# Pair products of a DLRM tower packed into four layer-1 chunks by small DMAs, with the last tile's late vectors kept apart

### What is the reference?

```python
# dense: 512 x 128 f32; ids: 512 x 26; 26 tables of 1000 to 125000 rows x 128 f32
e = stack([tbl_f[ids[:, f]] for f in range(26)], axis=1)
combined = concatenate([dense[:, None, :], e], axis=1)          # 512 x 27 x 128
interactions = einsum('bfd,bgd->bfg', combined, combined)
iu, ju = triu_indices(27, k=1)                                  # 351 pairs
z = concatenate([dense, interactions[:, iu, ju]], axis=1)       # 512 x 479
h = concatenate([z, dense], axis=1)                             # 512 x 607
h = maximum(h @ W_top1 + b_top1, 0)                             # W_top1 607 x 512
h = maximum(h @ W_top2 + b_top2, 0)                             # W_top2 512 x 256
y = h @ W_top3                                                  # 512 x 1
```

### What was edited?

The products are copied out of PSUM with one wide copy a batch (VectorE the first, ScalarE the second) into an SBUF buffer `z`. Then DMAs from SBUF to SBUF, 16 for the blocks and 16 for the four late vectors, 32 a tile on SP's queue, move the pairs into four packed chunks in place of seven. The next tile's copies into `z` wait for all moves of this tile, and layer 1 of a tile waits for its moves. The turns of the next tile now stand ahead of and behind layer 1 as a whole. W_top1 is laid out for the chunks on the host, and comes in two DMAs in place of 26; dense features come transposed. In the last tile the pairs without the four late vectors are multiplied first and moved by 16 DMAs on two queues; the late vectors' pairs are copied from PSUM straight into chunk 0.

```diff
+CHUNKS = 4
+ONES_ROW, ONES_CHUNK = 0, 1
+BLOCKS = [(1, 1, 4, 9), (2, 0, 9, 15), (2, 102, 21, 26), (3, 0, 15, 21)]
+CHUNK_ROWS = [Q * (NL - 1) + NV, 111, 127, 66]
+EARLY_MOVES = len(BLOCKS) * QUADS
...
-        pairs = sb("pairs", [128, ZC, TB])
-        phi = sb("phi", [128, ZC, TB], fp32r)
-        plo = sb("plo", [128, ZC, TB], fp32r)
+        z = sb("z", [128, SIDE * COLS, Q])
+        packed = sb("packed", [128, CHUNKS, TB])
+        phi = sb("phi", [128, CHUNKS, TB], fp32r)
+        plo = sb("plo", [128, CHUNKS, TB], fp32r)
...
+        def move_block(queue, t, n, s):
+
+            c, r, j0, j1 = BLOCKS[n]
+            skip = NL if LATE_SPLIT and t == LAST else 0
+            col = s % SIDE * (COLS - skip) - skip
+            queue.dma_start(packed[r:r + block_rows(j0, j1), c, s * Q:(s + 1) * Q],
+                            z[s * Q + j0 + 1 - skip:s * Q + NV - skip, col + j0:col + j1, :]).then_inc(packed_in, 16)
+
+        def move_late(queue, j, s):
+
+            queue.dma_start(packed[Q * j:Q * j + NV, 0, s * Q:(s + 1) * Q],
+                            z[s * Q:s * Q + NV, s % SIDE * COLS + j, :]).then_inc(packed_in, 16)
...
-            def load_w1z(a, b):
-
-                for i in range(a, b):
-                    p = Q * (i % QUADS)
-                    sp.dma_start(w1z[p + i + 1:p + NV, i // QUADS, :],
-                                 w1[pair_row(i):pair_row(i) + NV - 1 - i, :]).then_inc(w1z_in[piece_of(i)], 16)
+            def load_w1p(n):
+                c = parts(W1_PIECES[n])
+                sp.dma_start(w1p[:, c, :], w1_packed[:, c, :]).then_inc(w1p_in[n], 16)
...
-            sp.wait_ge(zeros_dve, 1)
-            sp.wait_ge(zeros_act, 1)
-
-            load_w1z(0, 8)
+            sp.dma_start(whole[:, 0, :], dense_t).then_inc(dense_in, 16)
             load_ids(2)
             load_table(2)
...
+            for t in range(TILES):
+                sp.wait_ge(z_dve, t + 1)
+                sp.wait_ge(z_act, t + 1)
+                if t == 0:
+                    sp.wait_ge(pads_zero, 2)
+                else:
+
+                    sp.wait_ge(phi_ready, t)
+                    sp.wait_ge(plo_ready, t)
+                for n in range(len(BLOCKS)):
+                    for s in range(QUADS if not LATE_SPLIT or t < LAST else SIDE):
+                        move_block(sp, t, n, s)
+                if not LATE_SPLIT or t < LAST:
+                    for j in LATE_GROUP:
+                        for s in range(QUADS):
+                            move_late(sp, j, s)
...
+            def products(t, first=0):
+
+
+
+
+                rows_of = ROWS - first
+                for n in range(GRAMS):
+                    if t == 0:
+
+                        pe.wait_ge(kept, BEFORE - 1 + n)
                     else:
+                        pe.wait_ge(z_act if n else z_dve, t)
                     for k in range(BATCH_K):
                         for s in range(0, QUADS, SIDE):
-                            few = vecT[:, n * BATCH_K + k, s:s + SIDE, :]
-                            last = nc.tensor.matmul(gram[n % 2][s * Q:s * Q + ROWS, k, 0:SIDE * SLOTS],
-                                                    few.rearrange("p s v -> p (s v)")[:, 0:ROWS],
-                                                    few[:, :, 0:SLOTS], start=True, stop=True)
+                            few = quad(n * BATCH_K + k)[:, s:s + SIDE, :]
+                            last = nc.tensor.matmul(gram[n][s * Q:s * Q + rows_of, k, 0:SIDE * (COLS - first)],
+                                                    few.rearrange("p s v -> p (s v)")[:, first:ROWS],
+                                                    few[:, :, first:COLS], start=True, stop=True)
                     last.then_inc(gram_done, 1)
-                    if n == 0 and hidden_before:
-                        turn_hidden(t - 1)
-
+
+            def late_products():
+
+                pe.wait_ge(z_act, TILES)
+                for k in range(Q):
+                    for s in range(0, QUADS, SIDE):
+                        few = quad(k)[:, s:s + SIDE, :]
+                        last = nc.tensor.matmul(late_gram[s * Q:s * Q + ROWS, k, :],
+                                                few.rearrange("p s v -> p (s v)")[:, 0:ROWS],
+                                                few[:, :, 0:NL], start=True, stop=True)
+                last.then_inc(gram_done, 1)
...
+                dense_part(acc, cols)
+                pe.wait_ge(phi_ready, t + 1)
+                upper_part(acc, cols, chunks)
+                pe.wait_ge(plo_ready, t + 1)
+                rest_part(acc, cols, chunks, True).then_inc(h1_done, 1)
...
+            for t in range(TILES - 1):
+                if t > 0:
+                    turn(t + 1, 0)
+                    turn(t + 1, 1)
+                layer1(t)
+                turn(t + 1, 2)
+                turn_hidden(t)
+                turn(t + 1, 3)
+                layer2(t)
+                if LATE_SPLIT and t + 1 == LAST:
+                    copied(group_no(LAST, NG - 1))
+                    pe.wait_ge(spread, TILES)
+                    products(LAST, first=NL)
+                    turn(LAST, NG - 1)
+                    copied(len(GROUPS))
+                    late_products()
+                else:
+                    turn(t + 1, 4)
+                    copied(group_no(t + 1, NG))
+                    pe.wait_ge(spread, t + 2)
+                    products(t + 1)
...
-        def pairs_copy(copy, s, n):
-
-            for jm in range(QUADS):
-                slots = len(range(jm, SLOTS, QUADS))
-                a = s % SIDE * SLOTS + jm
-                last = copy(pairs[jm * Q:jm * Q + NV, 0:slots, s * Q + n * BATCH_K:s * Q + (n + 1) * BATCH_K],
-                            gram[n % 2][s * Q:s * Q + NV, :, a:a + (slots - 1) * QUADS + 1:QUADS]
-                            .rearrange("p k c -> p c k"))
+        def vec_copy(copy, n):
+
+            group = GROUPS[n][1]
+            return copy(vecT[:, :, :, parts(group), :].rearrange("p a s v q -> p v (a s) q"),
+                        turned[n % 2][:, 0:len(group), :].rearrange("p v (b q) -> p v b q", q=PAIR))
+
+        def z_copy(copy, t, n):
+            cols = SIDE * (COLS - (NL if LATE_SPLIT and t == LAST else 0))
+            return copy(z[:, 0:cols, n * BATCH_K:(n + 1) * BATCH_K],
+                        gram[n][:, :, 0:cols].rearrange("p k c -> p c k"))
+
+        def late_copy(copy, s):
+            for j in LATE_GROUP:
+                last = copy(packed[j * Q:j * Q + NV, 0, s * Q:(s + 1) * Q],
+                            late_gram[s * Q:s * Q + NV, :, s % SIDE * NL + j])
             return last
...
+            def gram_copy(t):
+                dve.wait_ge(gram_done, t * GRAMS + 1)
+                if t > 0:
+
+                    dve.wait_ge(packed_in, 16 * MOVES * t)
+                z_copy(nc.vector.tensor_copy, t, 0).then_inc(z_dve, 1)
+
+            def packed_rest(n, c=slice(0, CHUNKS)):
+                dve.wait_ge(phi_ready, n)
+                rest(plo[:, c, :], packed[:, c, :], phi[:, c, :]).then_inc(plo_ready, 1)
...
+                if LATE_SPLIT and t + 1 == LAST:
+                    gram_copy(LAST)
+                    act.wait_ge(z_dve, TILES)
+                    act.wait_ge(z_act, TILES)
+                    act.wait_ge(plo_ready, LAST)
+                    for n in range(len(BLOCKS)):
+                        for s in range(SIDE, QUADS):
+                            move_block(act, LAST, n, s)
+                    group_copy(LAST, NG - 1)
+                else:
+                    group_copy(t + 1, NG - 1)
+                    gram_copy(t + 1)
+
+            if LATE_SPLIT:
+                act.wait_ge(gram_done, TILES * GRAMS + 1)
+                late_copy(nc.scalar.copy, 2)
+                late_copy(nc.scalar.copy, 3).then_inc(late_act, 1)
+                act.wait_ge(packed_in, 16 * (MOVES * LAST + EARLY_MOVES))
+                packed_upper(slice(1, CHUNKS))
+                act.wait_ge(late_dve, 1)
+                act.wait_ge(late_act, 1)
+                packed_upper(slice(0, 1))
+            else:
+                act.wait_ge(packed_in, 16 * MOVES * TILES)
+                packed_upper()
```

More of the change, by code:

```diff
@@ L14 @@
 TILES = BATCH // TB
+LAST = TILES - 1
 N1, N2 = 512, 256
+HALF = N1 // 2
 C1 = N1 // 128
 QUADS, Q = 4, 32
[L18 to L21, removed]
+PAIR = 2
+SIDE = 2
 GRP = 4
-SIDE = 2
+VPAD = Q
+ROWS = Q * (SIDE - 1) + NV
+BATCH_K = 16
+GRAMS = Q // BATCH_K
 GCOLS = Q * SIDE
-ROWS = Q * (SIDE - 1) + NV
-VPAD = Q
 SHARE = 125
+RING = 28
+WARM_UP = 21
+BEFORE = 6
+LATE_SPLIT = True
 PICKED_FIRST, PICKED_LATER = [8, 17, 18, 20, 25], [11, 13, 14]
@@ L33, with cut, group_no @@
 ACT_LOTS = [0, 2, 2, 2, 1, 1, 1, 2]
[L34 to L69, removed]
-FIRST_TURNS = [[], [0], [1], [2, 3], [4], []]
[L71 to L80, removed]
+LATE = [0, 1, 2, 3]
+REST = [f for f in range(FIELDS) if f not in PICKED + LATE]
+NL = len(LATE)
```

(280 more changed lines are left out.)

215 lines of the change are left out of this document (63 added, 152 removed).

### Where does the old version spend its time?

How to read it: one execution, slowest core, us unless ns; L and a number is a source line. 1 busy time by engine, 2 the same in 40 slices (tenths; PEclk the granted TensorE clock), 3 DMA queues, 4 the chain that set the end, 5 groups by cost and what they waited for, 6 DMA issues and landing times.

```text
span 125.1 us, 2469 instructions
## 1 busy us (share of the span) xinstructions
PE 98.6 (79%) x910; PEld 82.7 (66%) x910; DVE 73.4 (59%) x168; ACT 75.6 (60%) x168; POOL 79.2 (63%) x82
## 2 busy tenths in 40 slices
PE   4808996029999989749999999959439977896991
PEld 4806784027888779738987998639337744895980
DVE  5099600469798898999864678515832332197101
ACT  5625830056979899999885599536993012494130
POOL 2888887887877888788777777777787872000000
PEclk9985599965799999995999999999995999999999
DMA  3999999943779999931122222212221211000000
GB/s 51 182 247 246 224 220 232 263 111 86 221 183 236 226 170 238 298 88 46 42 54 56 60 50 50 55 51 58 52 51 45 62 43 42 5 5 0 0 0 1
DMA packets 7585, 13.60 MB, mean 109 GB/s; under 512 B 2463, under 2 KB 3743, under 8 KB 7575
## 3 DMA queue, kind: packets, MB, share of 16 engines
q1 hardware_dynamic: 5175, 8.54, 29.7%
q0 software_dynamic: 2400, 4.92, 15.8%
HBM read 13.46 MB, written 0.00 MB: 108 GB/s over the span
## 4 chain that ended last, share of the span: by engine, by line
DMA 29%; PE 28%; DVE 16%; ACT 8%; issue 8%; POOL 6%; SPq 1%; POOLq 1%; DVEq 0%; ACTq 0%
DMA raw<-in_tbl 17%; DMA idb<-in_ids_by_field 8%; DVE pairs L501 6%; POOL rows L318 6%; DMA rows<-in_tbl,idx 4%; DVE onehot L523 4%; PE h1p L405 4%; PE turned L356 3%; PE h1p L406 3%; PE gram L370 3%; ACT pairs L501 3%; PE h1p L413 3%; PE gram L336 2%; PE h1Tp L453 2%; DVE lo L513 2%
## 5 line engine op out<-in xcount | busy, mean ns | idle before, releaser
L318 POOL DMA_INDIRECT rows<-in_tbl,idx x75 | 78.5, 1046 | 24.1 <-issue 21.0
L336 PE MATMUL gram<-onehot,hi 125*128 125x512 f32 (+1 forms) x64 | 19.8, 463 | 13.1 <-ACT hi L631 6.6
L523 DVE TENSOR_SCALAR onehot<-idb,rowid 125x512 fp32r<-125x512 int32 (+1 forms) x53 | 20.7, 461 | 12.8 <-DMA idb<-in_ids_by_field 12.8
L336 PEld LDWEIGHTS gram<-onehot,hi 125*128 125x128 f32 x64 | 14.0, 234 | 16.1 <-issue 7.2
L501 DVE COPY pairs<-gram 27x112 f32<-27x112 f32 (+1 forms) x64 | 16.5, 258 | 6.4 <-PE gram L370 4.8
L631 ACT CAST hi<-raw 125x1024 fp32r<-125x1024 f32 x8 | 8.4, 1046 | 16.1 <-DMA raw<-in_tbl 16.1
L501 ACT COPY pairs<-gram 27x112 f32<-27x112 f32 (+1 forms) x64 | 15.2, 238 | 4.8 <-PE gram L370 2.8
L507 ACT COPY vecT<-turned 128x256 f32<-128x256 f32 (+1 forms) x12 | 9.9, 826 | 12.7 <-PE turned L356 12.7
L341 PE MATMUL gram<-onehot,lo 125*128 125x512 f32 (+1 forms) x64 | 17.0, 413 | 0.0
L356 PE MATMUL turned<-ident,rows 128*128 128x128 f32 x75 | 11.8, 278 | 6.3 <-DMA rows<-in_tbl,idx 6.0
L370 PEld LDWEIGHTS gram<-vecT 128*59 128x59 f32 x512 | 14.5, 134 | 3.1 <-issue 2.6
(11 more groups left out here) (73 smaller groups left out, 106.6 us busy)
## 6 DMA issues: line engine op xcount, KB each, us to landing
raw<-in_tbl SPq DMA_DIRECT2D x8, 480.0 KB
idb<-in_ids_by_field SPq DMA_DIRECT2D x8, 256.0 KB, 5.2
rows<-in_tbl,idx POOLq DMA_INDIRECT x75, 2.8
w1d<-in_W_top SPq DMA_DIRECT2D x2, 256.0 KB, 11.9
w2s<-in_W_top SPq DMA_DIRECT2D x1, 512.0 KB, 7.4
drows<-in_r_dense_features SPq DMA_DIRECT2D x1, 256.0 KB, 9.7
raw<-in_tbl SPq DMA_DIRECT2D x8, 20.0 KB
b2s<-in_b_top SPq DMA_DIRECT2D x1, 128.0 KB, 7.7
```

The lines of the kernel that those rows point to most:

```text
L318: pool.indirect_dma_start(rows[:, place(t, v), :], None, tables[v - 1][:, :], bass.IndirectOffsetOnAxis(ap=idx[:, t, v - 1:v], axis=0)).th ...
L336: nc.tensor.matmul(picked_acc[k][:, b], hi[:, k, c, :], onehot[:, k, c, b], start=(c == 0), stop=False)
L523: nc.vector.tensor_scalar(onehot[:, k, c, b], idb[0:SHARE, k, b], rowid[0:SHARE, c:c + 1], None, AluOpType.is_equal).then_inc(marked_dve, 1)
```

### How fast was the old version?

| what | value |
|---|---|
| median of 3 runs | 127.02 us (126.48 to 127.21) |
| profiled execution, its own time | 126.91 us |
| its span | 125.1 us, 2469 instructions |
| TensorE matmul busy | 98.6 us (79%) |
| VectorE, ScalarE, GpSimd busy | 73.4, 75.6, 79.2 us |
| GpSimd indirect DMAs | 75, mean 1046 ns |
| copies of pairs out of PSUM | 64 on VectorE, mean 258 ns; 64 on ScalarE, mean 238 ns |
| share of the last chain | DMA 29%, PE 28%, DVE 16%, ACT 8%, issue 8%, POOL 6% |

### Faster or slower?

Run time went up by 55.7%.

The kernel takes 200.35 us (196.59 to 202.28, 10 runs) where it took 127.12 (126.48 to 127.99): 1.557 times as long, 95% interval 1.547 to 1.567. The ratios here compare undisturbed runs of both kernels, while the medians are of all runs. The profiled execution took 202.32 us, its span 200.5 us; device time is some 1.8 us longer than the span, here as before (126.91 and 125.1). TensorE's matmuls are busy for 100.7 us, as before (98.6), but now that is 50% of the span.

A forecast was written before the change was run, and what follows sets the result against it. It took each tile's serial chain to bound the kernel: `z` ready at about 50 us, two 28.5 us cycles to 107, then about 26, 5, 5 and 5.3 us for the last tile: 148 us, range 137 to 157.

The forecast's parts named there:

- The direction and the mechanism: Whole kernel: slower, chance 0.88, as a serial path per tile of copies, moves, split, layer 1, turns and products outlasts the gathers.
- the cycle: One tile's serial path, from products through moves and layer 1 to the next: about 28.5 us, over 22.5 us for 18 gathers.
- the cycle without the moves: Per tile: upper part 0.6 us, 12 matmuls 3 to 5, turns 4.3, their copy 1.1, products 3.9, wide copy 1.1.
- the price of an issue: Moves on SP's queue: 0.33 us each, like weight rows; 32 take about 11 us, with landing 13.5 us a tile.
- 3 to 5 us for the 12: Layer 1 of each tile: 12 chunk matmuls at up to 0.41 us each, 3 to 5 us together.
- The way to be faster: If moves issue and land in about 4 us a tile, gathers set the pace, tail shrinks 3 to 4 us: 123 us; faster 0.10.

### Why the time came out as it did

**The main cause.** In each of the first three tiles 32 SBUF-to-SBUF moves are issued one after another on SP's queue, 0.70 us (late vectors) and 0.81 us (blocks) each in the median, in the only chain that leads from one tile to the next; the last tile issues 8 on each of two queues. From the first issue to the split of the chunks that is 27.5, 27.4 and 26.5 us in the first three tiles and 10.3 us in the last, 91.8 us in all, and only about 1.8 us of each of the long ones is a landing, the wait for the last move's data. With all moves left out the kernel took as long as before (ratio 1.004, interval 1.000 to 1.009): the whole 73 us is theirs.

**The direction and the mechanism were right.** The forecast was slower, because the products' copy, the moves, the split, layer 1, the remaining turns and the next products make one chain that outlasts the gathers. It named the cycle, and the cycle without the moves was nearly right: 15 us forecast, 16.2 and 16.4 measured. The gathers, which set the pace before at 1.25 us each, had ended some 90 us ahead of the end.

**The step that failed is the price of an issue.** The prediction took "the small DMAs to issue at the rate of these weight rows", 0.33 us, and so 13.5 us a tile with the landing. Those weight rows came from DRAM. With the same destinations, rows and count, a move took 0.32 us from DRAM and 0.70 us from SBUF; 512-byte rows from SBUF to SBUF took 0.73 us (0.82 with rows of 128 bytes in the same numbers), and a single 128-byte row still 0.59 us. In the one tile whose moves came from DRAM, first issue to split was 13.5 us. With the moves of all tiles taken from DRAM the kernel took 151.22 us, where 148 had been forecast for that price. So the time missed the range by one term, 14 us in each of three tiles and 5 in the last, which with the 148 makes 195 of the 200; 1.8 us more are the device time beyond the profile's span, which the sum left out, and the rest of each cycle came out 1.2 to 1.6 us longer than forecast. Nothing in the profile before had shown a DMA with SBUF at both ends; the one store from SBUF to DRAM issues in 0.36 us, so an SBUF source alone did not make an issue dear. That profile did show that one rate does not hold for all DMAs of SP's queue: two loads from DRAM that spread one row over 128 partitions (`b2s`, `w3s`) issued in 0.71 and 0.70 us.

**A second queue helps, as an issue-bound chain says.** With ScalarE's queue issuing half of the moves of two tiles, SP's part fell from 26 to 13.4 us and the time by 20.6 us, to 179.75 us. The Trainium skill says in "DMA: Bandwidth & Descriptors", section "Issuing engines are not separate DMA queues", that starting DMAs on several engines only saves the sequencer's time to start them, usually small beside the DMA itself. The first half agrees with that run; the second does not hold here, where one issue takes 0.70 to 0.81 us beside a landing of 1.8 us, and 26 us of issue in a row stand ahead of one such landing. "Perfetto Trace Analysis", section "What 'DMA-bound' means", of the Trainium skill lists a queue that is solid with DMA slices as one way to be bound by DMA, which is what SP's queue shows, busy 0.70 of every 0.74 us. The remedy that this section gives, larger descriptors, is hardly borne out: rows four times as long issued in 0.73 us in place of 0.82.

**The lower clock goes with the waits, and is small.** In the second and third wait, where TensorE is nearly idle, the granted clock is 0.57 and 0.58 of full speed, close to the lower of its two levels, 1.2 GHz of 2.4, and the matmuls of layer 1 behind them start 0.43 us apart, where the kernel before had 0.23. For 12 matmuls that is 2.4 us a tile (12 x 0.20). The prediction had nearly allowed for it: 3 to 5 us for the 12, which took 5.1 to 5.5. The windows of the changed kernel (us, PE, PEld, DVE, ACT, POOL busy, clock, DMA share, GB/s):

```profile
94.00:122.00 28.00, 0.91 (x5) 0.43 (x3) 0.69 (x1) 2.11 (x4) 9.95 (x11) 0.57 0.17 36
122.00:138.00 16.00, 14.55 (x172) 12.46 (x173) 3.92 (x8) 3.92 (x9) 0.00 (x0) 0.80 0.00 1
138.00:164.00 26.00, 0.48 (x3) 0.04 (x1) 0.07 (x1) 1.22 (x2) 0.00 (x0) 0.58 0.06 8
164.00:178.00 14.00, 12.63 (x162) 10.21 (x162) 3.33 (x7) 2.87 (x7) 0.00 (x0) 0.80 0.00 1
```

The even rows are work, the odd ones moves: for 26 and 28 us TensorE does less than 1 us of matmuls, and the DMA engines are busy 6% and 17%. It is neither compute nor bandwidth that is waited for.

**The way to be faster, as the prediction put it, was too hopeful.** It held that with moves of some 4 us a tile the tail behind the last gather would shrink by 3 to 4 us, to give 123 us. Even with no moves at all the kernel only reached the time before, and with the last tile whole as well a ratio of 0.979. So splitting the last tile costs 2 to 2.5% (1.004 to 0.979) where there are no moves, while with the moves as they are it saves 23.6 us: without it the kernel took 223.9 us, and 16 of these us are the last tile's wait, 26.5 us in place of 10.3. Why the tail gains so little the trace shows in part. In the profiled execution without moves and with the last tile whole (126.03 us) it is 19.0 us from the landing of the last gather to the end, where the kernel before has 19.4. The products of the last tile took 6.48 us in it at a granted clock of 0.53 to 0.61, after 6 us in which TensorE was busy for 2.55; in the kernel before the clock is 1.00 there and they take 3.7 us. At that pace the tail would have been some 2.8 us shorter, most of the 3 to 4 that were forecast (an estimate from this one execution; whether the shorter ones lose as much is not shown).

### What carries over to other kernels?

When many small DMAs enter a serial chain, price them by count times issue time on their queue, and take the issue time from a row with the same kinds of memory at both ends and a like shape: here SBUF to SBUF cost 0.70 us and DRAM to SBUF 0.32 us for the same rows. The copies that the DMAs replaced were far cheaper: 16 of 0.25 us a tile on each of two engines, some 4 us side by side, beside 26 us for 32 issues in the only chain. When a queue's row is solid while the DMA engines are mostly idle (6% to 25% here), spreading the issues over a second queue helps, and larger rows hardly do; that fewer moves would help too follows from the 0.59 us of a single row, and was not run.

### What did the runs show of the hardware that was not expected?

A DMA with SBUF at both ends held SP's queue for 0.59 us with a single 128-byte row, 0.70 us with 27 of them, 0.81 us in the median with 25 to 110 of them and 0.73 us with as many rows of 512 bytes. From DRAM, 27 rows and 25 to 110 rows alike held it for 0.32 us, and the store of the output to DRAM for 0.36 us. What the extra 0.4 to 0.5 us for the same rows are spent on, no run here shows. ScalarE's queue paid more than SP's for moves of the same sizes: 16 took 15.3 us beside SP's 13.4 us at the same time, and 14.5 beside 13.2 us a tile later, single ones up to 1.95 us.
